# A three-layer interaction network on one core: x_bc loaded in 32, 64 and 32 partitions, a quarter of it issued by ScalarE, and the first loads in another order

## The chip, the core and the metric

The kernel runs on one core of a Trainium2 chip. The core has five engines that run in parallel, each through its own instructions in order: TensorE (PE, matrix products), VectorE (DVE), ScalarE (ACT), GpSimd (POOL) and SyncE (SP, which here only issues DMAs). They meet at semaphores. DMAs run on 16 DMA engines that all issuing engines share. The metric is the device time of one launch, in microseconds (us).

## The reference

```python
# x: (2048, 39, 16); W0: (39*39, 128), W1 and W2: (39*64, 128)
def _cin(x, Ws, bs):
    h, outs = x, []
    for i, (W, b) in enumerate(zip(Ws, bs)):
        Wr = W.reshape(39, h.shape[1], 128)
        z = einsum('bfd,bgd->bfgd', x, h)                # every field of x times every row of h
        cur = relu(einsum('bfgd,fgl->bld', z, Wr) + b[None, :, None])
        if i != 2: h, direct = cur[:, :64], cur[:, 64:]
        else:      direct = cur
        outs.append(direct)
    return concatenate(outs, axis=1).sum(-1)             # (2048, 256)
```

For each of 2048 samples and 16 depths, three layers run in a row. A layer multiplies the 39 fields of x with the rows of h (layer 0: x itself), contracts the products with a weight, and half of its result is the h of the next layer.

## The kernel before

**Tiles.** 32 samples with 16 depths are the 512 columns of a block; there are 64 blocks. A tile is 128 rows of products of one block: in layers 1 and 2 the 64 rows of h times an even field in partitions 0 to 63, and the same 64 rows times an odd field in partitions 64 to 127. So these layers have 20 tiles. `x_bc` holds the fields of x repeated over partitions to match: a 64-partition DMA with the even fields and one with the odd fields for each group of 4 tiles (512 KB each, `load_x`, L288), 10 DMAs a block, two blocks in the buffer. They read `x_halves`, a copy of x that a few DMAs lay out in device memory ahead of use (`lay_out`, L280, five DMAs a block). Layer 0 has 7 tiles of 117 rows and reads `x_g` and `x_f` (L296, L298).

**A product's way.** DVE multiplies x_bc with h into `z` (L604), one or two slots of two tiles at a time. A slot is of one of three kinds. V and P: ACT rounds z to `z_h` (L496), and DVE (kind V) or POOL (kind P) takes the rest, `z_l` = z - z_h (L614); PE multiplies z_h by the high and the low part of the weight (L400) and z_l by the high part (L414). F: PE takes z as it is, in full precision (L392). Everything adds up in PSUM in `acc`; at the end of a layer ACT makes h from it (`act_relu_l0` L510 with h for layer 1, `act_relu_l1` L501), and the other half goes to `direct` (L514, L505; layer 2 L520), which DVE sums (L637).

**Periods.** A period is one block's turn in a list of slots that all engines follow in the same order: layer 1 of block v (7 products, 10 slots), layer 2 tiles 14 to 19 of block v-1 (3 slots), layer 0 of block v+1 (4 slots), layer 2 tiles 0 to 13 of block v (7 slots: P of tiles 0-1, V 2-3, P 4-5, F 6-7, P 8-9, F 10-11, P 12-13). Tiles 4 to 7 are one product of DVE, and so are tiles 10 to 13. The first period has no slots of block v-1 and begins with layer 0 of block 0. Offsets in slots say where ACT does its other work: `RELU_L0 = 6` puts `act_relu_l0` for block v+1 at the F slot of tiles 10-11; its h is what DVE's first product of the next period (layer 1, tiles 0-1) waits for.

**Waits around the loads.** `x_bc` is refilled by SP: for each group it waits until DVE has read the old tiles (`z_made`, counted up by each product when it is done), and once a period until the layout has landed (`laid_out`). At the start SP loads in the order: layouts of blocks 0 and 1, x_f and x_g, W1, x_bc of block 0 and W2; W1 and W2 land in the unused second half of x_bc (split tiles) and in `w_f` (F tiles). ACT lays W0 out in device memory and loads it. ACT rounds a weight to its high part (`act_split_w`), DVE takes the low part (`dve_split_w`); for W2 both stand five slots into layer 1 of block 0.

Of the kernel before, what the change touches and what calls it, by code (L numbers as in the profile page):

```python
# [9 lines left out]
L = 128  # L10
# [172 lines left out]
def build(nc, x_t, w0a_d, w0b_d, w1_d, w2_d, eye_d, b0_d, b1_d, b2_d, y_d):  # L183
# [6 lines left out]
    with ExitStack() as ctx:  # L190
# [3 lines left out]
        def sem(name):  # L194
# [50 lines left out]
        w0_loaded, w1_loaded, w2_loaded = sem("w0_loaded"), sem("w1_loaded"), sem("w2_loaded")  # L245
        w_f_loaded, bias_loaded = [None, sem("w1_f_loaded"), sem("w2_f_loaded")], sem("bias_loaded")
        w0_summed, w_high, w_low = sem("w0_summed"), sem("w_high"), sem("w_low")
# [36 lines left out]

        def load_x(queue, b, par, g, halves=(0, 1)):
            for half in halves:
                rows = x_halves[bass.ds(b, 1), half, GROUP * g:GROUP * (g + 1), :]
                queue.dma_start(x_bc[64 * half:64 * half + 64, par, GROUP * g:GROUP * (g + 1), :],  # L288
                                rows.to_broadcast([64, GROUP, NCOL])).then_inc(x_loaded[g][par], 16)

        def x_count(half):
            return 32 * (half + 1)

# [7 lines left out]

        def load_w(queue, n, split):
            tiles = (SPLIT_TILES if split else WHOLE_TILES)[n]
            done = ([None, w1_loaded, w2_loaded] if split else w_f_loaded)[n]
            for lo, hi in runs(tiles):
                at = tiles.index(lo)
                to = stage12[n] if split else w_f[n]
                queue.dma_start(to[:, at:at + hi - lo, :], [None, w1_d, w2_d][n][:, lo:hi, :]).then_inc(done, 16)

        def sp_period(sp, p):  # L310
            first, last = p.known and p.v == 0, p.known and p.v == NBLK - 1
            more = not p.known or p.v + 2 < NBLK
            if more:
                sp.wait_ge(laid_out[p.par], layouts(p.half + 1))
            if not p.known or p.v + LAYOUT_AHEAD < NBLK:
                lay_out(sp, p.v + LAYOUT_AHEAD, p.par)
            if first:
                sp.wait_ge(z_made, upto(p, last_of(p, 0, 0)))
                load_x_pairs(sp, 1)
                for g in range(NGROUP):  # L320
                    if weights_in(g):
                        sp.wait_ge(w_low, weights_in(g))
                    load_x(sp, 1, 1, g)
            elif not last:
                for g in range(NA, NGROUP):
                    done = max(n for n, s in enumerate(p.slots) if s.ahead == -1 and s.tiles[-1] < GROUP * (g + 1))
                    sp.wait_ge(z_made, upto(p, done))
                    load_x(sp, p.v + 1, 1 - p.par, g)
            if more:
                sp.wait_ge(z_made, upto(p, last_of(p, 0, 1)))  # L330
                load_x_pairs(sp, p.v + 2)
                for g in range(NA):
                    done = max(n for n, s in enumerate(p.slots) if s.layer == 2 and s.ahead == 0 and s.tiles[-1] < GROUP * (g + 1))
                    sp.wait_ge(z_made, upto(p, done))
                    load_x(sp, p.v + 2, p.par, g)
            sp.wait_ge(summed, p.v + 1)
            sp.dma_start(y_d[0, :, bass.ds(p.v * BB, BB)], y_sum[:, p.par, 0, :]).then_inc(y_stored[p.par], 16)
            if not first:
                sp.dma_start(y_d[1, :, bass.ds((p.v - 1) * BB, BB)], y_sum[:, p.par, 1, :]).then_inc(y_stored[p.par], 16)

        @block.sync
        def _(sp):
            lay_out(sp, 0, 0)
            lay_out(sp, 1, 1)
            sp.wait_ge(laid_out[0], layouts(0))
            load_x_pairs(sp, 0)
            load_w(sp, 1, True)
            load_x(sp, 0, 0, 0)
            load_w(sp, 1, False)
            for g in range(1, NGROUP):  # L350
                load_x(sp, 0, 0, g)
            load_w(sp, 2, True)
            load_w(sp, 2, False)
            sp.wait_ge(laid_out[1], layouts(0))
            for b in (2, 3):
                lay_out(sp, b, b % 2)
            for v in range(2):
# [60 lines left out]
        def pe_period(pe, p):  # L418
# [18 lines left out]
            for pos, s in enumerate(p.slots):  # L437
                if p.known and p.v == 0:
                    if s.layer < 2 and s.tiles[0] == 0:
                        catch_up(0, pos - 1)  # L440
                    if s.layer == 1 and s.tiles[0] == 0:
                        pe.wait_ge(w_high, 2)
                        pe.wait_ge(w_low, 2)
                        pe.wait_ge(w_f_loaded[1], 16 * len(runs(WHOLE_TILES[1])))
                    if s.layer == 2 and s.tiles[0] == 0:
                        pe.wait_ge(w_high, 3)
                        pe.wait_ge(w_low, 3)
                        pe.wait_ge(w_f_loaded[2], 16 * len(runs(WHOLE_TILES[2])))
                m = pe_high(pe, p, pos, s.kind == "F" and not late and all_begun(pos, pos))
# [20 lines left out]
        def act_split_w(act, n):  # L470
            at = 0
            if n == 0:
                act.wait_ge(w0_summed, 1)
                for k, (lo, hi) in enumerate(runs(SPLIT_TILES[0])):
                    m = nc.scalar.activation(w_h[0][:, at:at + hi - lo, :], stage0[:, lo:hi, :], ACT.Copy)
                    at += hi - lo
                m = nc.scalar.activation(w_f[0][:, :, :], stage0[:, WHOLE_TILES[0][0]:WHOLE_TILES[0][-1] + 1, :], ACT.Copy)
                m.then_inc(w_high, 1)
# [37 lines left out]
        def act_relu_l2(act, p, ahead, a):  # L516
# [3 lines left out]
            nc.scalar.activation(direct[:, 1, :], a[:, :], ACT.Relu, bias=bias[:, 2:3]).then_inc(drained[1], 1)  # L520

        def act_period(act, p):
            first, last = p.known and p.v == 0, p.known and p.v == NBLK - 1
            end = {(l, a): last_of(p, l, a) for l, a in {(s.layer, s.ahead) for s in p.slots}}
            for pos, s in enumerate(p.slots):
                act_round(act, p, pos)
                if first and pos == end[0, 0]:
                    act_split_w(act, 1)
                    act.wait_ge(bias_loaded, 48)
                    act_relu_l0(act, p, 0)  # L530
                if first and pos == end[0, 0] + 5:
                    act_split_w(act, 2)
                    act_copy_x_f(act, 1)
                if not first and not last and pos == X_F_AT:
                    act_copy_x_f(act, p.v + 1)
                if pos == min(end[1, 0] + RELU_L1, min(n for n, s in enumerate(p.slots) if s.layer == 2 and s.ahead == 0) - 1):
                    act_relu_l1(act, p)
# [6 lines left out]
        def _(act):  # L544
            for n, w in enumerate((w0a_d, w0b_d)):
                for j in range(KS):
                    act.dma_start(w0_rows[n, :, j:KS * T0:KS, :], w[j * F:(j + 1) * F, :, :]).then_inc(w0_laid_out, 16)
            act.wait_ge(w0_laid_out, 32 * KS)
            for n, to in enumerate((stage0, stage0_b)):
                act.dma_start(to, w0_rows[n].rearrange("f (j t) l -> (f j) t l", j=KS)).then_inc(w0_loaded, 16)  # L550
            for n, b_d in enumerate((b0_d, b1_d, b2_d)):
# [65 lines left out]
        def dve_split_w(dve, n):  # L617
            dve.wait_ge(w_high, n + 1)
            if n == 0:
                at, rs = 0, runs(SPLIT_TILES[0])  # L620
                for k, (lo, hi) in enumerate(rs):
                    m = nc.vector.tensor_tensor(w_l[0][:, at:at + hi - lo, :], stage0[:, lo:hi, :],
                                                w_h[0][:, at:at + hi - lo, :], ALU.subtract)
                    at += hi - lo
            else:
                m = nc.vector.tensor_tensor(w_l[n][:, :, :], stage12[n], w_h[n][:, :, :], ALU.subtract)
            m.then_inc(w_low, 1)
# [12 lines left out]
        def dve_period(dve, p):  # L640
# [3 lines left out]
            for pos, s in enumerate(p.slots):  # L644
# [11 lines left out]
                if first and pos == end[0, 0]:  # L656
# [3 lines left out]
                    dve_split_w(dve, 1)  # L660
                if first and pos == end[0, 0] + 5:
                    dve_split_w(dve, 2)
# [83 lines left out]
```

## Time and profile before

| | |
|---|---|
| median of 3 runs | 2338.34 us (2328.38 to 2351.22) |
| profiled execution: time | 2322.4 us |
| profiled execution: span | 2320.6 us |
| granted clock of PE, mean | 0.995 |
| busy, share of the span | PE 96%, DVE 92%, POOL 92%, ACT 68%, weight loads 68% |
| DMA engines, mean busy share | 88%, 206 GB/s |

The span is from the first to the last instruction of the profile; the time of the execution has 1.8 us around it. The slices of the profile are alike from the second on, so the time is 100 us of start, then periods of equal length. A name in a row such as `z_h<-z` is what an instruction writes and reads.

### The profile page before, as it was taken

Reading aid. Unit: us, or ns where it says so; the run is one execution under the profiler, and the core shown is the slowest. Engines: PE = TensorE matmul, PEld = TensorE weight load, DVE = VectorE, ACT = ScalarE, POOL = GpSimd, SP = SyncE. Lnnn points to the kernel's source line nnn. Section 1 sums busy time; section 2 is a strip of 40 time slices with the busy share of each in tenths; the row PEclk is TensorE's granted clock in tenths of the full one; section 3 lists DMA queues with packets and bytes.
Section 4 is the critical chain, followed back from the end, with each engine's and each line's share of the span. In section 5 each row is a group of like instructions: output and inputs, shape, how many; then the busy total and the mean of one; then the engine's idle time right before and its main releaser. Section 6 shows DMA issues by size and latency. Waiting matters only on the chain.

```text
span 2320.6 us, 35508 instructions
## 1 busy us (share of the span) xinstructions
PE 2238.0 (96%) x8448; PEld 1580.3 (68%) x8448; DVE 2145.5 (92%) x1477; ACT 1573.6 (68%) x1733; POOL 2127.5 (92%) x900
## 2 busy tenths in 40 slices
PE   2699999999999999999999999999999999999998
PEld 1477677677777767776776776776777776776775
DVE  2699999999999999999999999999999999999997
ACT  2477677677677667767766776676776776776775
POOL 2599999999999999999999999999999999999997
PEclk9899999999999999999999999999999999999999
DMA  8899898989988989998988988999988999989880
GB/s 211 207 229 207 214 217 202 218 212 205 219 204 211 219 212 202 215 214 204 219 208 206 220 208 205 216 211 206 215 211 207 217 207 210 217 205 217 210 198 3
DMA packets 100488, 477.85 MB, mean 206 GB/s; under 512 B 35240, under 2 KB 37518, under 8 KB 52024
## 3 DMA queue, kind: packets, MB, share of 16 engines
q1 hardware_dynamic: 98064, 475.99, 88.0%
q10 hardware_dynamic: 2408, 1.68, 0.3%
q8 instruction: 6, 0.10, 0.0%
q14 instruction: 10, 0.08, 0.0%
HBM read 475.50 MB, written 15.91 MB: 212 GB/s over the span
## 4 chain that ended last, share of the span: by engine, by line
PE 46%; DVE 14%; issue 14%; POOL 12%; ACT 10%; DMA 1%; SPq 1%; DVEq 1%; ACTq 0%; POOLq 0%
PE acc L400 24%; PE acc L414 13%; POOL z_l L614 12%; PE acc L392 10%; DVE z L604 9%; ACT z_h L496 6%; ACT h L510 3%; DVE y_sum L637 2%; DVE z_psum L604 2%; DMA x_bc<-in_W 1%; DVE z_l L614 1%; ACT h L501 1%; ACT direct L514 1%; SPq L288 0%; SPq L280 0%
## 5 line engine op out<-in xcount | busy, mean ns | idle before, releaser
L614 POOL TENSOR_TENSOR z_l<-z,z_h 128x1024 fp32r<-128x1024 f32 (+1 forms) x896 | 2127.3, 2409 | 188.8 <-ACT z_h L496 183.0
L496 ACT ACTIVATE z_h<-z 128x1024 fp32r<-128x1024 f32 (+1 forms) x896 | 935.8, 1058 | 635.1 <-DVE z L604 621.9
L604 DVE TENSOR_TENSOR z<-x_bc,h 128x2048 f32<-128x2048 f32 (+1 forms) x640 | 1176.2, 1854 | 45.1 <-POOL z_l L614 29.5
L400 PE MATMUL acc<-z_h,w_h 128*128 128x512 f32 (+1 forms) x2432 | 972.5, 400 | 71.9 <-ACT z_h L496 60.8
L400 PE MATMUL acc<-z_h,w_l 128*128 128x512 f32 (+1 forms) x2432 | 963.5, 396 | 0.0
L414 PE MATMUL acc<-z_l,w_h 128*128 128x512 f32 (+1 forms) x2432 | 865.9, 450 | 4.3 <-POOL z_l L614 1.6
L414 PEld LDWEIGHTS acc<-z_l,w_h 128*128 128x128 f32 (+1 forms) x2432 | 453.3, 188 | 260.5 <-issue 144.2
L400 PEld LDWEIGHTS acc<-z_h,w_h 128*128 128x128 f32 (+1 forms) x2432 | 458.3, 188 | 215.0 <-ACT z_h L496 60.3
L392 PE MATMUL acc<-z,w_f 128*128 128x512 f32 (+1 forms) x1152 | 547.2, 593 | 3.1 <-DVE z L604 3.1
L400 PEld LDWEIGHTS acc<-z_h,w_l 128*128 128x128 f32 (+1 forms) x2432 | 458.7, 189 | 105.4
L614 DVE TENSOR_TENSOR z_l<-z_psum,z_h 128x1024 fp32r<-128x1024 f32 (+1 forms) x320 | 390.7, 1221 | 40.9 <-ACT z_h L496 36.0
L496 ACT ACTIVATE z_h<-z_psum 128x1024 fp32r<-128x1024 f32 (+1 forms) x320 | 325.6, 1017 | 46.4 <-DVE z_psum L604 44.6
L604 DVE TENSOR_TENSOR z_psum<-x_bc,h 128x1024 f32<-128x1024 f32 x256 | 313.4, 1224 | 21.3 <-ACT h L510 20.6
L392 PEld LDWEIGHTS acc<-z,w_f 128*128 128x128 f32 (+1 forms) x1152 | 217.8, 189 | 155.6 <-issue 123.1
L604 DVE TENSOR_TENSOR z<-x_g,x_f_psum 117x1024 f32<-117x1024 f32 (+1 forms) x128 | 189.4, 1480 | 0.0
L604 DVE TENSOR_TENSOR z_psum<-x_g,x_f_psum 117x1024 f32<-117x1024 f32 x64 | 78.7, 1229 | 19.3 <-DVE z_l L614 12.9
L510 ACT ACTIVATE h<-acc,bias 64x512 f32<-64x512 f32 x128 | 83.2, 650 | 5.7 <-PE acc L414 2.4
L501 ACT ACTIVATE h<-acc,bias 64x512 f32<-64x512 f32 x128 | 82.5, 645 | 2.4 <-PE acc L414 0.8
L637 DVE TENSOR_REDUCE y_sum<-direct 128x64 f32<-128x1024 f32 (+1 forms) x64 | 76.9, 1201 | 0.0
L514 ACT ACTIVATE direct<-acc,bias 64x512 f32<-64x512 f32 x64 | 43.8, 685 | 7.4 <-DVE y_sum L637 5.8
L520 ACT ACTIVATE direct<-acc,bias 128x512 f32<-128x512 f32 x64 | 44.0, 688 | 6.9 <-PE acc L414 3.8
L505 ACT ACTIVATE direct<-acc,bias 64x512 f32<-64x512 f32 x64 | 43.9, 686 | 1.6
(13 smaller groups left out, 53.0 us busy)
## 6 DMA issues: line engine op xcount, KB each, us to landing
x_bc<-x_halves SPq DMA_DIRECT2D x640, 512.0 KB, 12.2
x_g<-x_pairs SPq DMA_DIRECT2D x64, 1638.0 KB
x_f<-x_pairs SPq DMA_DIRECT2D x64, 234.0 KB
x_pairs<-in_x_t SPq DMA_DIRECT2D x64, 78.0 KB
x_halves<-in_x_t SPq DMA_DIRECT2D x64, 40.0 KB
x_pairs<-in_x_t SPq DMA_DIRECT2D x64, 40.0 KB
x_halves<-in_x_t SPq DMA_DIRECT2D x64, 38.0 KB
out_y<-y_sum SPq DMA_DIRECT2D x128, 16.0 KB, 13.3
```

Of the source, the lines that this page charges most:

```text
L392: m = nc.tensor.matmul(a[:, :], w_f[s.layer][0:k, w, :], z_of(s)[0:k, j, :], start=t == 0, stop=stop and t == s.tiles[-1])
L400: m = nc.tensor.matmul(a[:, :], part[s.layer][0:k, w, :], z_h[0:k, slot, j, :], start=t == 0 and part is w_h, stop=False)
L414: m = nc.tensor.matmul(a[:, :], w_h[s.layer][0:k, w, :], z_l[0:k, slot, j, :], start=False, stop=stop and t == s.tiles[-1])
L496: nc.scalar.activation(z_h[0:r, slot, 0:n, :], z_of(s)[0:r, 0:n, :], ACT.Copy).then_inc(zh_made, 1)
L501: nc.scalar.activation(h2[p.par][H * half:H * half + H, :], acc[0][0:H, :], ACT.Relu, bias=bias[0:H, 1:2]).then_inc(h2_ready, 1)
L505: nc.scalar.activation(direct[0:H, 0, :], acc[0][H:L, :], ACT.Relu, bias=bias[H:L, 1:2]).then_inc(drained[0], 1)
L510: nc.scalar.activation(h1[H * half:H * half + H, :], acc[0][0:H, :], ACT.Relu, bias=bias[0:H, 0:1]).then_inc(h1_ready, 1)
L514: nc.scalar.activation(direct[H:L, 0, :], acc[0][H:L, :], ACT.Relu, bias=bias[H:L, 0:1]).then_inc(drained[0], 1)
L520: nc.scalar.activation(direct[:, 1, :], a[:, :], ACT.Relu, bias=bias[:, 2:3]).then_inc(drained[1], 1)
L604: nc.vector.tensor_tensor(out, in0, in1, ALU.mult).then_inc(z_made, len(mine))
L614: engine.tensor_tensor(z_l[0:r, lo, 0:n, :], z_of(s)[0:r, 0:n, :], z_h[0:r, hi, 0:n, :], ALU.subtract).then_inc(done, 1)
L637: nc.vector.tensor_reduce(y_sum[:, p.par, 0:n, :], direct[:, 0:n, :].rearrange("p a (b d) -> p a b d", d=D), AX.X, ALU.add).then_inc(summe ...
```

## The change

Three things are changed. The first: the rows of x_bc are put in another order. Partitions 0 to 31 and 96 to 127 hold even fields, 32 to 95 odd ones; a group is loaded by three DMAs of 32, 64 and 32 partitions, and the rows of W1 and W2 are loaded in four quarters to match, all 20 tiles together, into the second half of x_bc. The second: in the periods SP issues the quarter 0 to 31 and the middle, and ACT issues the last quarter, in `act_load_x`, right after the rounding of a slot at which a group has been read, with the waits that SP had. The third: at the start SP takes x_bc of group 0, W0, x_f and x_g, W1, the layout of block 1, the rest of x_bc, then x_f and x_g of block 1, W2, x_bc of block 1, and only then the layouts of blocks 2 and 3. W2 is split after layer 0 of block 1, and `act_relu_l1` of block 0 stands right behind layer 1.

```diff
-        at_2 = T1 * NCOL - len(SPLIT_TILES[2]) * L
-        at_1 = at_2 - len(SPLIT_TILES[1]) * L
+        at_2 = T1 * NCOL - T1 * L
+        at_1 = at_2 - T1 * L
...
-        def load_x(queue, b, par, g, halves=(0, 1)):
-            for half in halves:
+        def load_x(queue, b, par, g, quarters=(0, QUARTER, LAST_QUARTER)):
+            for half in range(2):
                 rows = x_halves[bass.ds(b, 1), half, GROUP * g:GROUP * (g + 1), :]
+                for at, n in (EVEN, ODD)[half]:
+                    if at not in quarters:
+                        continue
+                    queue.dma_start(x_bc[at:at + n, par, GROUP * g:GROUP * (g + 1), :],
+                                    rows.to_broadcast([n, GROUP, NCOL])).then_inc(x_loaded[g][par], 16)
...
+            if first:
+                for g in range(NGROUP):
+                    if weights_in(g):
+                        sp.wait_ge(w_low, weights_in(g))
+                    load_x(sp, 1, 1, g)
+                for b in (2, 3):
+                    lay_out(sp, b, b % 2)
...
-            else:
-                act.wait_ge([w1_loaded, w2_loaded][n - 1], 16 * len(runs(SPLIT_TILES[n])))
-                nc.scalar.activation(w_h[n][:, :, :], stage12[n], ACT.Copy).then_inc(w_high, 1)
+            else:
+                act.wait_ge([w1_loaded, w2_loaded][n - 1], 64)
+            for to, tiles in ((w_f[n], WHOLE_TILES[n]), (w_h[n], SPLIT_TILES[n])):
+                at = 0
+                for lo, hi in runs(tiles):
+                    m = nc.scalar.activation(to[:, at:at + hi - lo, :], staged[n][:, lo:hi, :], ACT.Copy)
...
+        def act_load_x(act, p, pos):
+            s = p.slots[pos]
+            b, par = (p.v + 2, p.par) if s.ahead == 0 else (p.v + 1, 1 - p.par)
+            if s.layer < 2 or (p.known and b >= NBLK) or (s.ahead and p.known and p.v == 0):
+                return
+            for g in range(NA) if s.ahead == 0 else range(NA, NGROUP):
+                if pos == max(n for n, o in enumerate(p.slots) if (o.layer, o.ahead) == (2, s.ahead) and o.tiles[-1] < GROUP * (g + 1)):
+                    act.wait_ge(laid_out[par], layouts(p.half + 1) if s.ahead == 0 or p.par else layouts(p.half))
+                    act.wait_ge(z_made, upto(p, pos))
+                    load_x(act, b, par, g, (LAST_QUARTER,))
...
             for pos, s in enumerate(p.slots):
                 act_round(act, p, pos)
+                act_load_x(act, p, pos)
```

On ACT, at the end of a period in the loop (layer 2, tiles 4-5, 8-9, then the h of the next block, then tiles 12-13). Before:

```order
L496 ACTIVATE z_h<-z 128x1024 [waits contracted,z_made]
L491 REGISTER_ALU
L496 ACTIVATE z_h<-z 128x1024 [waits contracted,z_made]
L508 REGISTER_ALU
L510 ACTIVATE h<-acc,bias 64x512 [waits contracted]
L510 ACTIVATE h<-acc,bias 64x512
L513 REGISTER_ALU
L514 ACTIVATE direct<-acc,bias 64x512 [waits summed]
L491 REGISTER_ALU
L496 ACTIVATE z_h<-z 128x1024 [waits contracted,z_made]
```

The same place in the changed kernel:

```order
L502 ACTIVATE z_h<-z 128x1024 [waits contracted,z_made]
L537 REGISTER_ALU [waits laid_out_even]
L296 ISA [waits z_made]
L296 DMA x_bc<-x_halves 32x2048
L497 REGISTER_ALU
L502 ACTIVATE z_h<-z 128x1024 [waits contracted,z_made]
L537 REGISTER_ALU [waits laid_out_even]
L296 ISA [waits z_made]
L296 DMA x_bc<-x_halves 32x2048
L514 REGISTER_ALU
L516 ACTIVATE h<-acc,bias 64x512 [waits contracted]
L516 ACTIVATE h<-acc,bias 64x512
```

An issue with its two waits now stands behind the roundings of tiles 4-5 and 8-9; the second stands between a rounding and the h.

On ACT in the first period, layer 2 of block 0 in the changed kernel (its first five slots; before, the same rows without the two DMAs):

```order
L502 ACTIVATE z_h<-z 128x1024 [waits contracted,z_made]
L502 ACTIVATE z_h<-z_psum 128x1024 [waits contracted,z_made]
L296 DMA x_bc<-x_halves 32x2048 [waits z_made,laid_out_even]
L502 ACTIVATE z_h<-z 128x1024 [waits contracted,z_made]
L296 DMA x_bc<-x_halves 32x2048 [waits z_made,laid_out_even]
```

The first of these waits is for the layout of block 2, which SP now issues behind the loads of x_bc of block 1.

## Rows read from the trace of the kernel before

**Rows 1.** Busy time of each engine from 150 to 2200 us.

```profile
150.00:2200.00 2050.00, 2036.80 (x7728) 1441.63 (x7727) 1954.75 (x1347) 1433.04 (x1581) 1944.70 (x820) 1.00 0.91 211
```

The columns are the length, then PE, weight loads, DVE, ACT and POOL busy (count), granted clock, DMA share, GB/s.

**Rows 2.** Who waited for whom from 150 to 2200 us: total, times, longest.

```profile
POOL z_l L614 <- ACT z_h L496: 103.5, 176, 0.8
...
DVE z_l L614 <- ACT z_h L496: 31.0, 58, 0.6
DVE z L604 <- POOL z_l L614: 29.0, 59, 0.5
DVE z_psum L604 <- ACT h L510: 18.9, 58, 0.4
```

**Rows 3.** DVE's sums, one a period, from 150 to 2200 us.

```profile
L637 DVE TENSOR_REDUCE y_sum<-direct x59: 1208/1209/1210, 164.9 to 2197.1; 128x64 f32<-128x1024 f32 x59
```

**Rows 4.** DVE, 999 to 1036 us: start, duration, instruction, idle before it.

```profile
1002.48 2.29 DVE L604 TENSOR_TENSOR z<-x_bc,h 128x2048 f32<-128x2048 f32 x1 [0.49 <-POOL z_l L614]
...
1006.94 3.41 DVE L604 TENSOR_TENSOR z<-x_bc,h 128x1024 f32<-128x1024 f32 x2
1010.63 1.23 DVE L604 TENSOR_TENSOR z_psum<-x_bc,h 128x1024 f32<-128x1024 f32 x1 [0.28 <-ACT h L510]
...
1013.56 1.23 DVE L614 TENSOR_TENSOR z_l<-z_psum,z_h 128x1024 fp32r<-128x1024 f32 x1 [0.58 <-ACT z_h L496]
```

**Rows 5.** ACT, 1005 to 1036 us.

```profile
1004.80 1.06 ACT L496 ACTIVATE z_h<-z 128x1024 fp32r<-128x1024 f32 x1 [1.18 <-DVE z L604]
1008.19 1.06 ACT L496 ACTIVATE z_h<-z 128x1024 fp32r<-128x1024 f32 x1 [2.33 <-DVE z L604]
1009.27 1.33 ACT L510 ACTIVATE h<-acc,bias 64x512 f32<-64x512 f32 x2
1010.62 0.68 ACT L514 ACTIVATE direct<-acc,bias 64x512 f32<-64x512 f32 x1
...
1028.13 2.00 ACT L496 ACTIVATE z_h<-z 128x1024 fp32r<-128x1024 f32 x2 [0.70 <-DVE z L604]
1030.71 1.03 ACT L496 ACTIVATE z_h<-z_psum 117x1024 fp32r<-117x1024 f32 x1 [0.57 <-DVE z_psum L604]
```

**Rows 6.** SP's issues of x_bc, 150 to 2200 us: duration min/median/max; landing.

```profile
L288 SPq DMA_DIRECT2D x_bc<-x_halves x588: 465/478/781, 150.2 to 2196.6; - x196
...
DMA to landing us min/median/max: 4.6/12.0/21.0
```

**Rows 7.** ACT's DMA issues at the start.

```profile
0.75 3.01 ACTq L547 DMA_DIRECT2D w_rows<-in_w0a  x3
...
9.48 0.88 ACTq L550 DMA_DIRECT2D x_bc<-w_rows  x2
```

**Rows 8.** PE behind its last long wait of the start.

```profile
99.53 1.98 PE L392 MATMUL acc<-z,w_f 128*128 128x512 f32 x4 [1.54 <-DVE z L604]
```

**Rows 9.** DVE at the start.

```profile
28.74 1.22 DVE L604 TENSOR_TENSOR z_psum<-x_g,x_f_psum 117x1024 f32<-117x1024 f32 x1
...
40.67 1.23 DVE L604 TENSOR_TENSOR z_psum<-x_bc,h 128x1024 f32<-128x1024 f32 x1 [1.03 <-ACT h L510]
...
76.02 1.23 DVE L604 TENSOR_TENSOR z_psum<-x_g,x_f_psum 117x1024 f32<-117x1024 f32 x1 [6.32 <-DMA x_g<-x_pairs]
...
97.19 2.29 DVE L604 TENSOR_TENSOR z<-x_bc,h 128x2048 f32<-128x2048 f32 x1 [5.37 <-PE acc L414]
...
99.99 1.22 DVE L604 TENSOR_TENSOR z_psum<-x_bc,h 128x1024 f32<-128x1024 f32 x1
```

**Rows 10.** ACT at the start.

```profile
56.35 1.91 ACT L481 ACTIVATE w_h<-x_bc 128x2048 fp32r<-128x2048 f32 x1 [6.14 <-DMA x_bc<-in_W]
...
88.21 1.06 ACT L496 ACTIVATE z_h<-z 128x1024 fp32r<-128x1024 f32 x1 [1.17 <-DVE z L604]
```

**Rows 11.** SP's issues of one layout at the start.

```profile
57.85 2.01 SPq L280 DMA_DIRECT2D x_halves<-in_x_t  x3
```

**Rows 12.** Busy time, clock, DMA share and GB/s from 70 to 80 us.

```profile
70.00:80.00 10.00, 7.15 (x24) 4.17 (x22) 3.98 (x4) 2.87 (x3) 2.85 (x2) 0.97 1.02 216
```

More of the change, by code:

```diff
@@ L44 @@
 PAIR_ROWS = 59
+QUARTER = 32
+ODD, EVEN = ((QUARTER, 2 * QUARTER),), ((0, QUARTER), (3 * QUARTER, QUARTER))
+LAST_QUARTER = 3 * QUARTER
 LAYOUT_DMAS = 5
@@ L300, in load_x_pairs, with load_w @@
                             ).then_inc(x_g_loaded, 16)
[L302 to L308, printed above, removed]
+        def load_w(queue, n):
+            w, done = [None, w1_d, w2_d][n], [None, w1_loaded, w2_loaded][n]
+            for to, at in enumerate((0, 3, 2, 1)):
+                queue.dma_start(staged[n][QUARTER * to:QUARTER * (to + 1), :, :],
+                                w[QUARTER * at:QUARTER * (at + 1), :, :]).then_inc(done, 16)
         def sp_period(sp, p):
@@ L316, in sp_period @@
                 lay_out(sp, p.v + LAYOUT_AHEAD, p.par)
[L317 to L324, printed above, removed]
+            if not first and not last:
                 for g in range(NA, NGROUP):
@@ L327, in sp_period @@
                     sp.wait_ge(z_made, upto(p, done))
[L328 removed]
+                    load_x(sp, p.v + 1, 1 - p.par, g, (0, QUARTER))
             if more:
@@ L343, in _ @@
             lay_out(sp, 0, 0)
-            lay_out(sp, 1, 1)
[L345 to L349, printed above, removed]
+            sp.wait_ge(laid_out[0], layouts(0))
+            load_x(sp, 0, 0, 0)
+            sp.wait_ge(w0_laid_out, 32 * KS)
+            for n, to in enumerate((stage0, stage0_b)):
+                sp.dma_start(to, w0_rows[n].rearrange("f (j t) l -> (f j) t l", j=KS)).then_inc(w0_loaded, 16)
+            load_x_pairs(sp, 0)
+            load_w(sp, 1)
+            lay_out(sp, 1, 1)
             for g in range(1, NGROUP):
                 load_x(sp, 0, 0, g)
-            load_w(sp, 2, True)
-            load_w(sp, 2, False)
             sp.wait_ge(laid_out[1], layouts(0))
-            for b in (2, 3):
-                lay_out(sp, b, b % 2)
+            first = Period(0, 0, 0)
+            sp.wait_ge(z_made, upto(first, last_of(first, 0, 0)))
+            load_x_pairs(sp, 1)
+            load_w(sp, 2)
             for v in range(2):
@@ L470, in act_split_w @@
         def act_split_w(act, n):
[L471 removed]
             if n == 0:
                 act.wait_ge(w0_summed, 1)
[L474 to L481 removed]
+            else:
[4 more added lines that the diff above has]
+                    m = nc.scalar.activation(to[:, at:at + hi - lo, :], staged[n][:, lo:hi, :], ACT.Copy)
+                    at += hi - lo
+            m.then_inc(w_high, 1)
         def act_copy_x_f(act, b):
@@ L530, in act_period @@
                     act_relu_l0(act, p, 0)
-                if first and pos == end[0, 0] + 5:
+                if first and pos == end[1, 0]:
+                    act_relu_l1(act, p)
+                    act_copy_x_f(act, 1)
+                if first and pos == end[0, 1]:
                     act_split_w(act, 2)
-                    act_copy_x_f(act, 1)
                 if not first and not last and pos == X_F_AT:
                     act_copy_x_f(act, p.v + 1)
-                if pos == min(end[1, 0] + RELU_L1, min(n for n, s in enumerate(p.slots) if s.layer == 2 and s.ahead == 0) - 1):
+                if not first and pos == min(end[1, 0] + RELU_L1, min(n for n, s in enumerate(p.slots) if s.layer == 2 and s.ahead == 0) - 1):
                     act_relu_l1(act, p)
@@ L618, in dve_split_w @@
             dve.wait_ge(w_high, n + 1)
[L619 to L626, printed above, removed]
+            at = 0
+            for lo, hi in runs(SPLIT_TILES[n]):
+                m = nc.vector.tensor_tensor(w_l[n][:, at:at + hi - lo, :], staged[n][:, lo:hi, :],
+                                            w_h[n][:, at:at + hi - lo, :], ALU.subtract)
+                at += hi - lo
             m.then_inc(w_low, 1)
@@ L660, in dve_period @@
                     dve_split_w(dve, 1)
-                if first and pos == end[0, 0] + 5:
+                if first and pos == end[0, 1]:
                     dve_split_w(dve, 2)
```

17 lines of the change are left out of this document (5 added, 12 removed).

## The prediction

> **What bounds the kernel now.** I read the windows first: from 150 to 2200 us PE is busy 2036.8 of 2050 us and DVE and POOL 95% each [rows 1]. That looks like a PE bound with DVE close behind, and says little on which wait ends last. The list of waits says more. No engine waits for a DMA there, though the DMA engines are 91% busy [rows 1]; what recurs, once a period each, is DVE waiting for ACT's h, for ACT's z_h and for POOL's z_l [rows 2]. The sums of DVE give the period: 58 of them from 164.9 to 2197.1 us, 35.04 us each [rows 3]. So the loads are hidden, and the question is what ACT's new work does to the loop DVE to ACT to DVE.
>
> That loop is read at the end of a period. DVE makes the product of tiles 8-9 at 1006.94; it is 1.21 us long, and behind it, in the same row, the product of tiles 10 to 13 ends at 1006.94 + 3.41 = 1010.35 [rows 4]. ACT rounds tiles 8-9 at 1008.19, goes straight on to h at 1009.27, has it at 1010.60, and DVE starts the next block's layer 1 at 1010.63, having waited only 0.28 us [rows 4, 5]. ACT makes h while DVE still makes the product of tiles 10 to 13.
>
> **The x_bc layout.** The bytes are the same. In the periods nobody waits for x_bc [rows 2], a DMA lands 12.0 us after its issue in the median and 21.0 at most [rows 6], and its tiles are needed most of a period later. The new partition order and the added issue on SP (its issues are 0.48 us [rows 6], two a group as before, now one smaller) cost nothing while that cover holds; it is over half a period thick. Term: 0.
>
> **ACT's issues, the four that fit.** An issue takes 0.48 us on SP in the loop (0.78 at most) [rows 6], with a register instruction or two ahead of it. On ACT the trace has two sorts: 0.44 each (0.88 for two) and 1.00 each (3.01 for three, many short rows) [rows 7]. The nearest is SP's, since it is the same transfer; I take 0.55 with the registers, and keep 0.40 and 1.00 as ends. Behind the rounding of layer 2 tiles 2-3 ACT idles 1.18 us, behind that of tiles 4-5 2.33 us: covered even at 1.00. Behind tiles 14-15 it idles 0.70 and behind tiles 18-19 0.57 [rows 5]: covered at 0.55 with nothing to spare. At 1.00 they are not: the first pushes the roundings by 0.30, the second by another 0.43, and ACT is then busy without a break up to the roundings on which POOL waits, and DVE behind POOL [rows 2, 4].
>
> **The fifth issue.** It stands at the F slot of tiles 10-11, ahead of h, and it waits until those tiles have been read, that is for the end of the product of tiles 10 to 13 at 1010.35. ACT is in order, so h, the second half for `direct` and the rounding of tiles 12-13 are queued behind it; DVE's next layer 1 waits for h, POOL for the rounding. Step by step: the wait ends 1010.38, the issue 1010.93, h (1.33 [rows 5]) 1012.26, DVE starts at 1012.30 in place of 1010.63: 1.67 us later. What of that can be won back before the next such point? DVE's work from its first layer 1 product to the end of the next product of tiles 10 to 13 takes 1010.35 + 35.04 - 1010.63 = 34.76 us now. In it are two idle gaps of 0.58 and 0.49 [rows 4]. The first is the wait for ACT's rounding of tiles 0-1, which in the new order stands behind `direct` and the rounding of tiles 12-13 just as before, counted from h: it stays. The second is a wait for POOL, which waits for ACT's roundings, which wait for DVE: it moves with the rest. So the period becomes 34.76 + 1.95 = 36.71. With a few hundredths for the issue behind tiles 18-19 I take +1.70. It holds in periods 1 to 61 (the last two load no further block): 61 x 1.70 = **+104 us**. With 0.40 for an issue it is 1.52, +93; with 1.00 it is 1.67 + 0.45 + 0.73 = 2.85, +174. If both DVE gaps were won back it would be 1.70 - 1.07 = 0.63, +38.
>
> PE gets more idle time, up to some 2 us at one place a period. After a wait of 1.54 us its matmuls went on at the old pace (four in 1.98 us) [rows 8], so I cost the clock at nothing.
>
> **The start.** Before, block 1's layer 1 begins at 99.99 [rows 9]. Estimate for the new order, by the same rows:
> - W0, x_f and x_g now stand ahead of W1, behind 1 MB of x_bc. All that up to x_g is 3.8 MB; from 10 us at some 250 GB/s it lands near 24.5, and layer 0 starts there, not at 28.74 [rows 9]: -4. Layer 1 of block 0 begins 4 us early too, at 36.9 instead of 40.67.
> - The 10 us that DVE stood still for W2 inside layer 1, and ACT's 6.14 in them [rows 10], go: W2 is split later. Next late is x_bc of block 0: behind W1, 4 MB at 216 GB/s [rows 12] are through near 50. Layer 1 ends at 54, not 77.
> - Layer 0 of block 1 waits for ACT's h2 and x_f copy, starts at 57; its roundings end at 64, W2 is split until 69.5, and layer 2 starts. ACT rounds two slots, to 73.
> - Then a new wait. ACT's first issue needs the layout of block 2. SP issues that behind groups 3 and 4 of block 1, which wait for W2's low part at 69.5: six issues of 0.6, five of the layout of some 0.7 (2.01 for three [rows 11]), so 77; the 2 MB ahead of it at 216 GB/s last until 80. ACT stands until about 81 and rounds tiles 4-5 at 82. Before, from that rounding at 88.21 to the end of the product of tiles 10 to 13 at 99.48 took 11.3 us [rows 9, 10], with PE late; now 8 to 11. Then the fifth issue and h, 2 us: block 1's layer 1 begins at 92 to 95. I take 93.
>
> **-7 us**, with ends: -25 if the layout has landed in time, +5 if the DMAs run no faster than before and the layout lands 10 us later.
>
> The start's loads, x_bc most of them, move at 216 GB/s with the DMA engines fully busy [rows 12]. On that, the Trainium skill (SBUF — State Buffer, "Door 1: The DMA port swizzle") says that partitions 0 to 63 reach only half of the 16 ports, while a range across partition 64 reaches both halves. By it the middle DMA of a group would run faster, the 2 MB ahead of the layout would end some 2 us sooner, and the start term would be -9, not -7; the term above is without it.
>
> **The sum.** 2322.4 + 104 - 7 = 2419 on the scale of the profiled execution, whose time is 16 us under the median of the runs. Part of what sets the runs apart may be PE's pace, on which the new loop does not depend, so I add half: **2428 us**.
>
> **Rivals.**
> - *DVE takes its gaps back.* If the two gaps are slack that an early POOL and ACT give up, a period costs 0.63: 2322 + 38 - 7 + 8 = 2361 (up to 2395 if only one gap goes). For: PE has needed almost the whole period until now. Against: both gaps are released by engines that are themselves delayed.
> - *PE is the bound, and DVE's delay is slack (not slower).* PE busy 99.4% speaks for it. All of DVE's 1.6 us of idle time a period would then be slack; it decides from the point at which the delay at h is under 1.6 us and POOL follows. Then 61 x 0.1 = 6 us are left, and with the best start, -25, this is 2322 + 6 - 25 + 8 = 2311; with -7, 2329. Against: DVE's idle time is released by ACT and POOL, not PE [rows 2]. The same point in the Trainium skill (Trainium Kernel Development and Optimization, "Performance Expectations"): matmul busy time misleads and the weight loads' share tells; here that is 1441.6 of 2050, 70%, which speaks against this rival and leaves its chance small.
> - *Issues on ACT are dear*, as those at 1.00: 2322 + 174 - 7 + 8 = 2497.
> - *The wait does nothing*: if the product were done when ACT comes to it. The rows say it ends 1.1 us later than the rounding of tiles 8-9 (1009.25 and 1010.35); only the issue would cost. I count this with the first rival.
>
> **How the numbers follow.** Forecast 0.78 (2400 to 2460: 93 to 122 for the loop, the start's ends -15 and +5, the scale 0 or 16), DVE takes its gaps back 0.08, PE bound 0.06, dear issues 0.08. The range 2375 to 2470 holds the forecast and reaches into the first and the last rival. A measurement of this kernel can tell about 1%: faster by more than that 0.03, within 0.04, slower 0.93.
>
> **What would show it.** In the changed profile: sums of DVE 36.7 us apart; ACT idle about 1.1 us for DVE's z ahead of an issue, and 0.55 for the issue; DVE idle some 2 us for h (L516) each period; PE busy near 95% from 150 us on; no wait for a DMA in the periods; ACT waiting near 73 to 81 us for a layout; block 1's layer 1 at 93. It would be wrong if the period stayed near 35.0, or if h were made before the product's end.

## The result and the profile after the change

The changed kernel takes **2431.89 us** in the median of 4 runs (2430.61 to 2432.08), the kernel before 2333.36 (4 runs, 2326.06 to 2351.22): a ratio of 1.0408, with a 95% interval of 1.0356 to 1.0460. It is slower by 4%. The profiled execution took 2431.9 us, that of before 2322.4, so there are 109.5 us to account for. Of the 39 runs of before, these and those beside the experiments, all but one lie at 2320.6 to 2330.2 or at 2343.4 to 2366.2 us, at a like clock and for a cause that stays open, so differences under 1% are read below from the period and the start.

First the windows from 150 to 2200 us (length, then PE, weight loads, DVE, ACT and POOL busy with counts, granted clock, DMA share, GB/s), which answer [rows 1]:

```profile
150.00:2200.00 2050.00, 1959.34 (x7362) 1365.47 (x7361) 1861.42 (x1283) 1365.88 (x1506) 1852.54 (x781) 1.00 0.80 201
```

All engines lost: PE from 2036.8 to 1959.3 us, or 99.4% to 95.6%, DVE, ACT and POOL by 4.7% each. When all of them fall together, none of them became the bound; a loop through several of them got longer. The clock is still 1.00, and the DMA engines are less busy than before (0.80 for 0.91), so neither TensorE's clock nor the transfers took the time. The list of waits (total, times, longest) names the loop; it answers [rows 2]:

```profile
ACT z_h L502 <- DVE z L622: 534.9, 390, 2.3
POOL z_l L632 <- ACT z_h L502: 194.5, 167, 2.5
...
DVE z_psum L622 <- ACT h L516: 115.3, 56, 2.1
...
ACT h L516 <- PE acc L423: 98.0, 56, 1.8
...
DVE z_l L632 <- ACT z_h L502: 29.7, 55, 0.6
DVE z L622 <- POOL z_l L632: 28.1, 56, 0.5
```

DVE's wait for h was 18.9 us in 58 periods and is 115.3 in 56: 2.06 us each time for 0.33. Its other two waits a period, for z_h and for POOL, are what they were (29.7 and 28.1 for 31.0 and 29.0). A wait of ACT ahead of h is new, 1.75 us each time. The list puts it down to PE's acc, but PE is not what ended it: the rows below show that h starts 0.65 us behind the end of a product of DVE, with an issue in between. POOL waits longer for ACT (194.5 for 103.5), behind the same point.

The period follows from the sums of DVE, which answer [rows 3]:

```profile
L652 DVE TENSOR_REDUCE y_sum<-direct x58: 1208/1209/1212, 169.8 to 2266.5; 128x64 f32<-128x1024 f32 x58
```

(2266.5 - 169.8) / 57 = 36.78 us for 35.04, 1.75 more. Times 61 that is 106.6 us.

The place itself, first DVE and then ACT (start, duration, instruction, idle time before it); they answer [rows 4, 5]:

```profile
1012.43 2.29 DVE L622 TENSOR_TENSOR z<-x_bc,h 128x2048 f32<-128x2048 f32 x1 [0.50 <-POOL z_l L632]
...
1016.89 3.41 DVE L622 TENSOR_TENSOR z<-x_bc,h 128x1024 f32<-128x1024 f32 x2
1022.41 1.23 DVE L622 TENSOR_TENSOR z_psum<-x_bc,h 128x1024 f32<-128x1024 f32 x1 [2.11 <-ACT h L516]
...
1025.26 1.23 DVE L632 TENSOR_TENSOR z_l<-z_psum,z_h 128x1024 fp32r<-128x1024 f32 x1 [0.50 <-ACT z_h L502]
```

```profile
1014.75 1.07 ACT L502 ACTIVATE z_h<-z 128x1024 fp32r<-128x1024 f32 x1 [1.23 <-DVE z L622]
1014.96 0.33 ACTq L296 DMA_DIRECT2D x_bc<-x_halves  x1
1018.14 1.06 ACT L502 ACTIVATE z_h<-z 128x1024 fp32r<-128x1024 f32 x1 [2.32 <-DVE z L622]
1020.46 0.37 ACTq L296 DMA_DIRECT2D x_bc<-x_halves  x1
1020.95 1.33 ACT L516 ACTIVATE h<-acc,bias 64x512 f32<-64x512 f32 x2 [1.75 <-PE acc L423]
1022.31 0.68 ACT L520 ACTIVATE direct<-acc,bias 64x512 f32<-64x512 f32 x1
```

Read the two together. The product of tiles 10 to 13 ends at 1016.89 + 3.41 = 1020.30. ACT is done with the rounding of tiles 8-9 at 1019.20 and stands for 1.10 us; the issue starts at 1020.46, h at 1020.95, and DVE's next layer 1 at 1022.41. Before, h ran 1.08 us ahead of that product's end; now it starts 0.65 us behind it. The other issue shown, at 1014.96, starts inside a rounding that runs from 1014.75 to 1015.82, and nothing waits for it.

**The start** lost a little too. DVE, for [rows 9]:

```profile
27.74 1.23 DVE L622 TENSOR_TENSOR z_psum<-x_g,x_f_psum 117x1024 f32<-117x1024 f32 x1 [6.65 <-DMA x_g<-x_pairs]
...
39.34 1.23 DVE L622 TENSOR_TENSOR z_psum<-x_bc,h 128x1024 f32<-128x1024 f32 x1 [0.40 <-issue]
...
52.70 2.29 DVE L622 TENSOR_TENSOR z<-x_bc,h 128x2048 f32<-128x2048 f32 x1 [0.65 <-DMA x_bc<-x_halves]
63.04 1.23 DVE L622 TENSOR_TENSOR z_psum<-x_g,x_f_psum 117x1024 f32<-117x1024 f32 x1 [8.05 <-DMA x_g<-x_pairs]
...
71.98 2.43 DVE L639 TENSOR_TENSOR w_l<-x_bc,w_h 128x768 fp32r<-128x768 f32 x3 [3.73 <-ACT w_h L485]
...
98.15 2.29 DVE L622 TENSOR_TENSOR z<-x_bc,h 128x2048 f32<-128x2048 f32 x1 [17.02 <-PE acc L423]
...
102.33 1.23 DVE L622 TENSOR_TENSOR z_psum<-x_bc,h 128x1024 f32<-128x1024 f32 x1 [1.29 <-issue]
```

ACT's h for layer 2 and its copy of x_f, then its first issue and the rounding queued behind it, for [rows 10]:

```profile
60.02 1.33 ACT L507 ACTIVATE h<-acc,bias 64x512 f32<-64x512 f32 x2 [3.93 <-PE acc L423]
...
62.08 0.60 ACT L491 ACTIVATE x_f_psum<-x_f 117x512 f32<-117x512 f32 x1
...
89.60 0.34 ACTq L296 DMA_DIRECT2D x_bc<-x_halves  x1
...
90.38 1.06 ACT L502 ACTIVATE z_h<-z 128x1024 fp32r<-128x1024 f32 x1 [12.64 <-DMA x_pairs<-in_x_t]
```

SP's issues that the layout stands behind, for [rows 11], and the windows in which it is on its way, for [rows 12]:

```profile
39.09 38.32 SPq L296 DMA_DIRECT2D x_bc<-x_halves  x15
...
77.46 2.13 SPq L285 DMA_DIRECT2D x_halves<-in_x_t  x3
```

```profile
70.00:75.00 5.00, 2.83 (x11) 1.66 (x9) 3.02 (x4) 1.94 (x3) 1.81 (x1) 1.00 0.83 218
75.00:80.00 5.00, 3.23 (x8) 2.48 (x8) 5.00 (x5) 2.08 (x2) 2.39 (x1) 0.57 1.01 234
80.00:85.00 5.00, 0.52 (x2) 0.00 (x0) 1.13 (x2) 0.00 (x0) 0.00 (x0) 0.50 0.99 230
85.00:90.00 5.00, 0.00 (x0) 0.00 (x0) 0.00 (x0) 0.00 (x0) 0.00 (x0) 0.50 0.29 106
```

SP comes to the first layout at 77.46, since groups 3 and 4 of block 1 wait for W2's low part. Its small transfers then go through full DMA engines (1.01 and 0.99 at 234 and 230 GB/s), ACT stands 12.64 us and issues at 89.60, and from 85 us until then every compute engine is idle. Block 1's layer 1 begins at 102.33 for 99.99: +2.3 us. With the periods, 106.6 + 2.3 = 108.9 of the 109.5 us are found.

### The profile page after: what moved, and what is told of

It is laid out like the page before. It is cut to its first block, busy times and chain, and to the rows that moved or that the text cites. A ratio compares the mean times of both kernels' runs of the same rounds, so it can differ in the third digit from the quotient of the medians.

```text
span 2430.1 us, 36780 instructions
## 1 busy us (share of the span) xinstructions
PE 2261.3 (93%) x8448; PEld 1573.4 (65%) x8448; DVE 2145.4 (88%) x1480; ACT 1576.9 (65%) x1740; POOL 2127.2 (88%) x900
## 4 chain that ended last, share of the span: by engine, by line
PE 38%; DVE 19%; issue 15%; POOL 12%; ACT 10%; DMA 2%; ACTq 2%; DVEq 1%; SPq 1%; POOLq 0%
PE acc L409 20%; DVE z L622 12%; POOL z_l L632 12%; PE acc L423 10%; PE acc L401 8%; ACT z_h L502 6%; DVE y_sum L652 3%; DVE z_psum L622 2%; ACT h L516 2%; ACT direct L520 2%; ACTq L296 2%; DVE z_l L632 1%; DMA x_pairs<-in_x_t 1%; DMA x_g<-x_pairs 1%; ACT h L507 1%
## 5 line engine op out<-in xcount | busy, mean ns | idle before, releaser
L491 ACT ACTIVATE x_f_psum<-x_f 117x512 f32<-117x512 f32 x64 | 38.7, 604 | 10.9 <-DMA x_f<-x_pairs 9.4
L511 ACT ACTIVATE direct<-acc,bias 64x512 f32<-64x512 f32 x64 | 44.0, 688 | 1.6
(11 smaller groups left out, 59.6 us busy)
```

## The experiments

Eight kernels ran. Each diff is against the changed kernel. A period is the distance of DVE's sums, read as above; "block 1 at" is where DVE's first layer 1 product of block 1 starts, the end of the start phase. The first four ran on one chip, the other four together on another. Each ratio is to the runs of before that were taken beside the experiment (25 for the first four, 10 for the others), not to the four of the table's first row. A difference under 2% counts as "same" there, so only the changed kernel, e3 and e6 are slower by that measure, and none is faster.

| kernel | median us (runs) | ratio to before, 95% | profiled us | period | block 1 at |
|---|---|---|---|---|---|
| before | 2333.36 (4) | | 2322.4 | 35.04 | 99.99 |
| changed | 2431.89 (4) | 1.0408 (1.0356 to 1.0460) | 2431.9 | 36.78 | 102.33 |
| e1_relu_first | 2322.12 (10) | 0.9937 (0.9894 to 0.9980) | 2330.1 | 35.04 | 107.34 |
| e2_sp_issues_all | 2313.86 (10) | 0.9922 (0.9882 to 0.9962) | 2313.0 | 35.04 | 90.26 |
| e3_wait_only | 2389.46 (4) | 1.0257 (1.0207 to 1.0307) | 2393.2 | 36.24 | 97.56 |
| e4_issue_only | 2323.50 (10) | 0.9961 (0.9923 to 1.0000) | 2323.6 | 35.03 | 101.21 |
| e5_relu_first_layouts_early | 2317.10 (5) | 0.9961 (0.9946 to 0.9976) | 2317.8 | 35.04 | 94.74 |
| e6_layouts_early | 2421.73 (4) | 1.0407 (1.0384 to 1.0429) | 2422.7 | 36.77 | 92.53 |
| e7_sp_issues_relu_early | 2291.00 (4) | 0.9847 (0.9829 to 0.9866) | 2291.2 | 34.68 | 90.25 |
| e8_act_issues_relu_early | 2298.31 (4) | 0.9885 (0.9862 to 0.9908) | 2299.0 | 34.76 | 93.09 |

The last two columns carry the profiled times: from e2, 61 x 1.20 for the period and 7.3 for the start give 2313.0 + 80.5 = 2393.5 for e3, whose profiled execution took 2393.2; for e1, 17.1 for the start gives 2330.1. For the others the two columns give the profiled time to within 1 us, for e6 to 2. So the start of a single execution can be read to a us or two, but it scatters from one execution to the next: that of e1 is 8 us above its own median, and in it all of the start is late (ACT rounds W2 at 75.69, in the changed kernel at 69.86).

The theory: h queued behind the fifth issue of ACT, by its wait and its length, is the whole loss of the periods. The rivals: ACT's issues cost time wherever they stand; or the new partition order, or the second queue, does.

### h ahead of the issue

```diff
                 act_round(act, p, pos)
-                act_load_x(act, p, pos)
...
                 if (0, 1) in end and pos == end[0, 1] + RELU_L0:
                     act_relu_l0(act, p, 1)
+                act_load_x(act, p, pos)
```

> Only edit to the changed kernel: ScalarE's issues of the last quarter stand at the end of a slot's work, so the one of tiles 10-11 comes behind h and its direct half, no longer ahead of them. Theory A (the wait for the product of tiles 10 to 13 ahead of h, and the issue behind it, make the whole loss): the period goes from 36.78 us back to 35.04, 61 x 1.74 = 106 us, so 2432 - 106 = 2326 us; DVE's idle time for h falls from 2.11 to about 0.3 us. Theory B (ScalarE's five issues, the second queue or the new partition order cost wherever they stand): all of these are still there, so it stays above 2400 us.

All five issues and their waits are still ACT's, and the period is back at 35.04. The wait for h is as short as before:

```profile
DVE z_psum L622 <- ACT h L516: 18.9, 58, 0.4
```

So what costs is not that ACT waits or issues, but that h stands behind it. The start keeps its loss: ACT stands 13.99 us for the layout there.

### SP issues all three transfers of a group

```diff
-                    load_x(sp, p.v + 1, 1 - p.par, g, (0, QUARTER))
+                    load_x(sp, p.v + 1, 1 - p.par, g)
...
-                    load_x(sp, p.v + 2, p.par, g, (0, QUARTER))
+                    load_x(sp, p.v + 2, p.par, g)
...
-                act_load_x(act, p, pos)
```

> The changed kernel with all three DMAs of a group issued by SyncE in the periods, none by ScalarE; partition order and first loads stay. Theory A: as before the change in the periods, 35.04 us each, 2326 us, since SyncE's third issue hides. Theory B, in the form that the new partition order slows DVE, PE or the transfers: stays above 2400 us. For the transfers alone: if the middle DMA (32 to 95) is what makes them shorter, the DMA engines' busy share stays near the 0.80 of the changed kernel; if ScalarE's queue is, it goes back towards 0.91.

The partition order and the new order of the first loads stay, and the period is 35.04: the new layout costs nothing. Nor does it gain anything in the periods. What is gained, 9.7 us against before, is the start (90.26 for 99.99), where ACT no longer stands for a layout. The windows from 150 to 2200 us and the wait for h:

```profile
150.00:2200.00 2050.00, 2036.61 (x7724) 1440.86 (x7723) 1954.02 (x1347) 1431.77 (x1579) 1945.83 (x820) 1.00 0.82 212
```

```profile
DVE z_psum L621 <- ACT h L516: 19.2, 59, 0.4
```

### The wait without the issue

The kernel of the last section, with one wait more; the diff is against that kernel:

```diff
                 if (0, 1) in end and pos == end[0, 1] + RELU_L0:
+                    if not last and (not p.known or p.v + 2 < NBLK):
+                        act.wait_ge(z_made, upto(p, pos))
                     act_relu_l0(act, p, 1)
```

> As the kernel in which SyncE issues everything, with one wait put back on ScalarE: ahead of h it waits for the product of tiles 10 to 13, and issues nothing. Theory A splits its 1.74 us a period into the wait (product's end to h's start to layer 1's first product: 0.03 + 1.33 + 0.03 = 1.4 in place of 0.28, so +1.1) and the issue (+0.6). So this one should be +1.1 x 61 = 69 us over the kernel without the wait: 2326 + 69 = 2395 us, period 36.15. If the wait is harmless (slack in DVE): 2326 us.

The period is 36.24, 1.20 above that of the last kernel. The chain, on DVE and on ACT:

```profile
1034.77 3.41 DVE L623 TENSOR_TENSOR z<-x_bc,h 128x1024 f32<-128x1024 f32 x2
1039.65 1.23 DVE L623 TENSOR_TENSOR z_psum<-x_bc,h 128x1024 f32<-128x1024 f32 x1 [1.47 <-ACT h L516]
```

```profile
1038.29 1.33 ACT L516 ACTIVATE h<-acc,bias 64x512 f32<-64x512 f32 x2 [1.22 <-DVE z L623]
```

h starts 0.11 us behind the product's end (1038.18), for 0.65 in the changed kernel; the 0.54 between them is the issue, and it is also what the period still lacks: 36.78 - 36.24. With no issue in the way the profile names the right releaser, DVE z.

### The issue without the wait

The issue of group 1 (tiles 4 to 7, read long before) moves to the slot of tiles 10-11, ahead of h, and that of group 2 (tiles 8 to 11), which has to wait, stands behind `direct`. The condition that finds a group's last slot is shortened to `if ...` here.

```diff
-                if pos == max(n for n, o in enumerate(p.slots) if ...):
+                at = [max(n for n, o in enumerate(p.slots) if ...) for k in (g, 2 if s.ahead == 0 else g)]
+                if pos == (at[1] if s.ahead == 0 and g == 1 else at[0]) and behind == (s.ahead == 0 and g == 2):
...
-                    act.wait_ge(z_made, upto(p, pos))
+                    act.wait_ge(z_made, upto(p, at[0]))
...
-                act_load_x(act, p, pos)
+                act_load_x(act, p, pos, False)
...
+                act_load_x(act, p, pos, True)
```

> The issue without the wait: ahead of h ScalarE issues the quarter of tiles 4-7, which have long been read, and the one of tiles 8-11 comes behind the direct half. Theory A with the trace of the changed kernel, where ScalarE's issues begin 0.2 to 0.35 us into a rounding that is still running and take 0.32 to 0.37: the issue runs beside the rounding of tiles 8-9 (1.06 us) and costs nothing, period 35.04, 2326 to 2332 us. Rival (the issue keeps ScalarE from starting h, as assumed in the prediction, 0.5 to 0.6 us): period up to 35.04 + 0.6 - 0.0, about 2326 + 0.5 x 61 = 2357 us.

ACT, and DVE behind it:

```profile
1009.47 1.06 ACT L502 ACTIVATE z_h<-z 128x1024 fp32r<-128x1024 f32 x1 [2.33 <-DVE z L624]
1009.68 0.32 ACTq L296 DMA_DIRECT2D x_bc<-x_halves  x1
1010.55 1.33 ACT L516 ACTIVATE h<-acc,bias 64x512 f32<-64x512 f32 x2
1011.79 0.37 ACTq L296 DMA_DIRECT2D x_bc<-x_halves  x1
```

```profile
1011.91 1.23 DVE L624 TENSOR_TENSOR z_psum<-x_bc,h 128x1024 f32<-128x1024 f32 x1 [0.28 <-ACT h L516]
```

The period is 35.03: an issue ahead of h costs nothing. It starts 0.21 us into the rounding that runs, is over before it, and h follows the rounding's end at 1010.53 by 0.02 us. Behind a wait nothing runs on ACT, so the same issue lies bare at 0.54 us. The two parts are thus not independent prices: 0 for the issue alone, 1.20 for the wait alone, 1.75 together. Its 10 us above e2 are the start (101.21 for 90.26).

### The layouts of blocks 2 and 3 earlier

First on the kernel with h ahead of the issue (e5), then on the changed kernel by itself (e6): SP issues the two layouts ahead of group 3 of block 1, so ahead of the wait for W2's low part.

```diff
                 for g in range(NGROUP):
+                    if g == 3:
+                        for b in (2, 3):
+                            lay_out(sp, b, b % 2)
                     if weights_in(g):
                         sp.wait_ge(w_low, weights_in(g))
                     load_x(sp, 1, 1, g)
-                for b in (2, 3):
-                    lay_out(sp, b, b % 2)
```

> The kernel with the issue behind h, and at the start SyncE lays out blocks 2 and 3 ahead of groups 3 and 4 of x_bc of block 1 (in the 30 us in which it waits for W2's low part). If ScalarE's wait for the layout (12.6 us, to 89.6 us, in the changed kernel) is what made the start late, block 1's layer 1 begins at about 90 us, as in the kernel where ScalarE issues nothing (90.3), and not at 102: 2322 - 11 = 2311 us. If the landing of x_bc or PE at half clock sets the start: no change, 2322 us.

> The changed kernel with only that: the layouts of blocks 2 and 3 ahead of groups 3 and 4 of x_bc of block 1. The issues and the wait ahead of h stay, so the period stays 36.78 us. The start alone: block 1's layer 1 from 102.3 to about 91 us, 2432 - 11 = 2421 us; unchanged, 2432 us, if the layout was not the cause.

In the changed kernel it does what was expected: ACT's first issue is at 80.31 for 89.60, and the wait ahead of the rounding behind it is 3.32 us for 12.64:

```profile
80.31 0.34 ACTq L296 DMA_DIRECT2D x_bc<-x_halves  x1
...
81.08 1.06 ACT L503 ACTIVATE z_h<-z 128x1024 fp32r<-128x1024 f32 x1 [3.32 <-DMA x_pairs<-in_x_t]
```

Block 1's layer 1 begins at 92.53, 9.8 us earlier, the median falls by 10.2, and the period stays 36.77: start and periods are two separate losses that add. On the kernel with h ahead of the issue the start gained less than expected, 94.74 and not 90, and the time, 2317.1 where 2311 was expected. The 2 us by which its start stays behind that of e6 are within the scatter of the start. By the medians the same edit is worth 5.0 us on e1 and 10.2 on the changed kernel; why it is less on e1 is open. So is why the layout of block 2, whose last DMA SP had issued by 59.6 us in e6, let ACT go only at 80.31.

### h two slots earlier

If the loop over h sets the period, an h that is made earlier must shorten it, and must make ACT's wait harmless. `act_relu_l0` moves from six slots behind the last slot of the next block's layer 0 to four, in all periods but the first. In e7 SP issues everything, in e8 ACT keeps its issues and waits; both have the early layouts.

```diff
-                if (0, 1) in end and pos == end[0, 1] + RELU_L0:
+                if (0, 1) in end and pos == end[0, 1] + (RELU_L0 if first else 4):
                     act_relu_l0(act, p, 1)
```

> SyncE issues everything, the layouts come early, and ScalarE makes the h of the next block two slots earlier (behind tiles 6-7, into its idle 2.33 us ahead of the rounding of tiles 8-9). DVE's wait for h (0.3 us a period) goes, and the rounding of tiles 12-13 follows its product at once (1 us earlier). If the loop from the rounding of tiles 8-9 over h to layer 1 sets the period, it falls from 35.04 to 34.5 to 34.7 us (PE's own matmuls take about 34.5), 61 x 0.4 = 25 us: about 2314 - 25 = 2289 us. If PE is the bound already: 35.0, 2314 us.

> The changed kernel, its issues and its wait for the product of tiles 10 to 13 where they are, with the layouts early and h two slots earlier. Theory A says that the wait costs only because h is queued behind it. Then it is free here, and the period is that of the kernel in which SyncE issues everything with h early: 34.5 to 34.8 us, about 2290 to 2295 us. Rival (the wait and the issue cost on ScalarE whatever is behind them, through the rounding of tiles 12-13, on which POOL waits): 0.5 us a period more, about 2320 us.

Both take less time than the kernel before, by 1.5% and 1.2%: less than the 2% that count as faster, but with intervals that leave out 1, and their slowest runs (2291.24 and 2302.77) lie below the fastest of all runs of before (2320.6). The windows of e7 from 150 to 2200 us, and DVE at the end of a period:

```profile
150.00:2200.00 2050.00, 2047.06 (x7804) 1457.37 (x7802) 1968.83 (x1360) 1448.48 (x1597) 1965.88 (x828) 1.00 0.83 213
```

```profile
1023.36 3.41 DVE L622 TENSOR_TENSOR z<-x_bc,h 128x1024 f32<-128x1024 f32 x2
1026.69 1.22 DVE L622 TENSOR_TENSOR z_psum<-x_bc,h 128x1024 f32<-128x1024 f32 x1
```

DVE goes from the product of tiles 10 to 13 straight into layer 1, without the 0.28 us for h. The period falls by 0.36 us, to 34.68, with PE's matmuls unchanged, so PE was not the bound at 35.04. Now it is busy 2047.06 of 2050 us, and ACT, which in the list of waits of before has none for PE, waits for it once a period. That speaks for PE as the bound of e7; no run tests it.

```profile
ACT z_h L503 <- PE acc L424: 101.6, 59, 1.7
```

With ACT's issues (e8) the period is 34.76: wait and issue, which cost 1.75 us a period ahead of h, cost 0.08 once h stands ahead of them. ACT behind the product of tiles 10 to 13, in e7, where that product ends at 1026.77, and in e8, where it ends at 1031.97:

```profile
1027.39 1.06 ACT L503 ACTIVATE z_h<-z 128x1024 fp32r<-128x1024 f32 x1 [1.73 <-PE acc L424]
```

```profile
1032.13 0.37 ACTq L296 DMA_DIRECT2D x_bc<-x_halves  x1
1032.67 1.06 ACT L503 ACTIVATE z_h<-z 128x1024 fp32r<-128x1024 f32 x1 [1.81 <-PE acc L424]
```

What comes next on ACT is the rounding of tiles 12-13, which needs the same product, so the wait for it adds nothing. The rounding starts 0.62 us behind the product in e7, without an issue, and 0.70 in e8: the issue lies in a gap that ACT has anyway, all but 0.08 us of it.

## Why the prediction was right, and where it was not

- **The wait takes h along: right, and shown.** DVE's idle time for h was to be some 2 us and is 2.11; ACT was to stand 1.1 us and stands 1.10. With the wait behind h (e1), or without wait and issue (e2), the loss is gone, and the wait alone brings most of it back (e3).
- **Its size: near.** +1.70 a period and +104 us were forecast, +1.75 and +106.6 measured. (The "58 sums" are 59 with 58 distances; the period of 35.04 is right.) The split, 1.12 for waiting and 0.55 for the issue, is 1.20 and 0.54 by e3. The issue itself is 0.32 to 0.37 us on ACT, shorter than the 0.55 taken; but from product's end to h it is 0.65 where 0.58 was taken, since 0.16 and 0.12 us of idle time stand around it. The two offset each other.
- **The four issues that fit: right, with too narrow a reason.** I had them covered by ACT's idle time, with "nothing to spare" behind tiles 14-15 and 18-19. They start while an activation runs instead, at 1012.22, 1014.96, 1037.93 and 1040.18 (the second is shown above, within 1014.75 to 1015.82), so they need no gap. The rival of dear issues falls with this.
- **DVE does not take its gaps back: right.** They are 0.50 and 0.50 us (0.49 and 0.58 before). PE was no bound either: with the same matmuls the period fell from 35.04 to 34.68 us once h came early (e7). Neither share told this beforehand. The 99.4% of PE is no fixed amount of work: the same matmuls are busy 34.8 us a period before, 35.2 in the changed kernel and 34.6 in e7. And the share of weight loads, which I held against a PE bound, is 70% before and 71% in e7, where PE is busy 99.9%.
- **The clock at nothing: right** for the periods, 1.00 in the windows. In the start it was 0.57 from 75 to 80 us, behind 5 us of which PE was busy 2.83, and 0.50, the lower of its two levels (1.2 GHz), from 80 to 90, in which PE was busy 0.52 us. The forecast did not have this; what it cost on top of the wait was not measured.
- **The x_bc layout, 0: right.** The list of waits of the periods has none for a DMA, and e2's period is 35.04.
- **The start, -7 us: wrong; it was +2.3.** The step that failed is the estimate of when layer 0 of block 1 begins and when the layout of block 2 lands. Layer 0 of block 0 began at 27.74, not 24.5 (3.8 MB from 10 us at 250 GB/s give 25.2). DVE was through layer 1 at 54.99, near the forecast of 54, but block 1's layer 0 began at 63.04 and not at 57. The row puts DVE's 8.05 us down to x_g; but ACT's copy of x_f, which the product needs too, was done no earlier than 62.68. It stood behind an h for which ACT had waited for PE until 60.02, 5 us behind DVE's last product of layer 1, and that lag was not in the forecast. In e2 and e6 the row names this copy (64.96 and 63.06), so the load alone does not explain the delay. W2's low part was then done at 71.98 + 2.43 = 74.4 and not at 69.5: 4.9 us of the miss. The wait of ACT for the layout was foreseen, from 73 to 81, but it hangs on that point: SP's groups 3 and 4, 2 MB, went out from 74.4 on, the first layout at 77.46, where the forecast had its last issue at 77, and at 230 GB/s the 2 MB alone last until 83 or later, by estimate. The layout, issued behind them, let ACT go at 89.60, 8.6 us behind the forecast, of which 3.7 are its own. From there to block 1's layer 1 it was 12.7 us for 12. Having the layout earlier is worth 9.8 us (e6). The end +5 was named for a layout 10 us late, and the start went towards it.
- **The half of 16 us for the scale, +8: wrong.** The profiled execution of the changed kernel, 2431.9, is its own median to 0.1 us. The 2338.34 that I took for the level of before is a single run, the middle one of three that lie 23 us apart, and no part of the 16 us came back in the changed kernel. This error and that of the start cancel: -7 + 8 = +1 was forecast, +2.3 + 0 measured. So 2428 being within 4 us of 2431.89 is better than its terms were; two of them were off by 8 and 9 us.

On the partition order, the rows say that a period's DMA work fell from 0.91 x 35.04 = 31.9 us [rows 1] to 0.82 x 35.04 = 28.7 us with SP alone (e2), for the same bytes. By this the trace agrees in direction with the Trainium skill (SBUF — State Buffer, "Door 1: The DMA port swizzle"), by which 64 partitions across partition 64 reach both halves of the ports and 64 below it only one. It brought no time in the periods, where no engine waits for these loads. That the start would gain another 2 us by it cannot be read off, since its loads were reordered at once. The second queue gave nothing either: with ACT's issues the DMA share at the same period is 0.84 (e1). The Trainium skill (DMA: Bandwidth & Descriptors, "Issuing engines are not separate DMA queues") has all issuing engines' transfers end on the same 16 engines; the trace agrees, 29.4 us of DMA work a period for 28.7.

## What to carry to other kernels

An engine runs in order, so a DMA that is given to a compute engine brings its wait with it: before moving it, ask what is queued behind that wait, and put it behind the instruction that another engine waits for. A busy share of 99% on one engine does not say that a 1.7 us delay elsewhere is hidden; the waits that recur once a period say more, and taking one of them away (h two slots earlier) is what showed where the slack was. Where the instruction behind the wait needs the same product, as in e8, the wait costs nothing. And check the terms of a forecast one by one: two wrong ones of opposite sign look like a hit.

## What was not expected of the hardware

- An issue on ACT takes 0.32 to 0.37 us in the periods and runs beside a running activation; h followed 0.02 us behind the rounding that covered it. Behind a wait, with nothing running, the same issue costs 0.54 us. SP's take 0.48 [rows 6].
